# A mixture-of-experts stage with slots of 256 rows, weights loaded per slot, and rows scattered with their number

### What does this kernel compute?

```python
def moe(x, gate_w, gate_b, W1, b1, W2, b2):
    logits = x @ gate_w.T + gate_b
    top = jnp.argmax(logits, axis=-1)
    onehot = jax.nn.one_hot(top, N_EXPERTS, dtype=x.dtype)
    h = jax.nn.relu(jnp.einsum('btd,ehd->bteh', x, W1) + b1)
    y = jnp.einsum('bteh,edh->bted', h, W2) + b2
    return jnp.einsum('bted,bte->btd', y, onehot)
...
x = x + mla_attention(rmsnorm(x, norm1_w), Wq, Wdkv, Wuk, Wuv, Wo, ln_g, ln_b)
x = x + moe(rmsnorm(x, norm2_w), gate_w, gate_b, W1, b1, W2, b2)
```

### Which lines change?

The `to_features` phase is taken out: inside the experts phase ScalarE scales the tokens, TensorE turns a group of four tiles, and the gate matmuls of a group follow the transposes of the next. A slot has 256 rows, 19 slots in all. The hidden matmuls put the inner units on partitions (W1 is the stationary operand), so that the hidden transposes are gone and the bias comes with ScalarE's relu. The 1 MB of W1 for a slot's expert is loaded in each slot. Each scattered row has a 257th column with the token's number; the slot's result is scattered straight to the token's place by that number, and read back with plain loads at the end. The scratch rows are filled from an input tensor in DRAM (with numbers past the tokens) instead of from a zeroed tile.

```diff
-            pool.memset(zero[:], 0.0).then_inc(zeroed, 1)
-            pool.wait_ge(zeroed, 1)
-            slots = NT + NE - 1
-            for s in range(slots):
-                pool.dma_start(scr["sorted"][s * P:(s + 1) * P, :], zero[:]).then_inc(cleared, 16)
-            pool.wait_ge(cleared, slots * 16)
+            part = SORTED // 4
+            for s in range(4):
+                pool.dma_start(scr["sorted"][s * part:(s + 1) * part, :], w["blank"][s * part:(s + 1) * part, :])\
+                    .then_inc(cleared, 16)
+            pool.wait_ge(cleared, 4 * 16)
...
+    HM, ST = DHID // P, 2
+    SLOTS, PER = NT // ST + NE - 1, ST * P
+    GT = 4
...
+    rows, ids = sb("ex_rows", [P, NT, D + 1]), sb("ex_ids", [P, NT])
+    w1 = [sb(f"ex_w1{u}", [P, KD, DHID]) for u in range(2)]
...
+            def load_w(s, u):
+                e = sp.value_load(te[0:1, bass.ds(s, 1)], min_val=0, max_val=NE - 1)
+                sp.dma_start(w1[u][:], w["w1"][:, :, bass.ds(e * DHID, DHID)]).then_inc(w1_in[u], 16)
+
+            sp.wait_ge(slots_ready, 1)
+            for s in range(2):
+                load_w(s, s)
...
+            slots_of(sp, first, step, lambda: None)
+            for u in range(2):
+                sp.wait_ge(ys_st[u], (SLOTS + 1 - u) // 2 * ST * 16)
+            for j in range(NT // GT):
+                sp.dma_start(rows[:, j * GT:(j + 1) * GT, 0:D],
+                             scr["chosen"][j * GT * P:(j + 1) * GT * P, :].rearrange("(a p) d -> p a d", p=P))\
+                  .then_inc(back_in[j], 16)
+            for j in range(NT // GT):
+                sp.wait_ge(summed, j + 1)
+                b, i = divmod(j, NT // B // GT)
+                sp.dma_start(out[b, i * GT * P:(i + 1) * GT * P, :].rearrange("(a p) d -> p a d", p=P),
+                             acc[:, j * GT:(j + 1) * GT, :]).then_inc(written, 16)
+            sp.wait_ge(written, NT // GT * 16)
...
             pool.wait_ge(slots_ready, 1)
+            pool.wait_ge(numbered, 1)
+            pool.wait_ge(scaled, NT)
             for t in range(NT):
-                pool.wait_ge(scaled, t + 1)
                 pool.indirect_dma_start(scr["sorted"][:, :], bass.IndirectOffsetOnAxis(ap=slot[:, t:t + 1], axis=0),
                                         rows[:, t, :], None).then_inc(scattered, 16)
-            for u in range(2):
-                pool.wait_ge(ys_st[u], (SLOTS + 1 - u) // 2 * 16 + YS_AHEAD)
-            for t in range(NT):
-                if t >= BACK:
-                    pool.wait_ge(summed, t - BACK + 1)
-                pool.indirect_dma_start(back[t % BACK][:], None, scr["chosen"][:, :],
-                                        bass.IndirectOffsetOnAxis(ap=slot[:, t:t + 1], axis=0)).then_inc(back_in[t % BACK], 16)
+            for s in range(SLOTS):
+                u = s % 2
+                pool.wait_ge(to_done, s + 1)
+                for a in range(ST):
+                    pool.wait_ge(ys_done, s * ST + a + 1 + AHEAD)
+                    pool.indirect_dma_start(scr["chosen"][:, :], bass.IndirectOffsetOnAxis(ap=to[u][:, a:a + 1], axis=0),
+                                            ys[u][:, a, :], None).then_inc(ys_st[u], 16)
...
+            def features(g):
+                pe.wait_ge(scaled, GT * (g + 1))
+                for k in range(KD):
+                    if g >= 2:
+                        pe.wait_ge(stored, KD * (g - 2) + k + 1)
+                    for a in range(GT):
+                        last = pe.transpose(tr[g % 2][k][:, a * P:(a + 1) * P], rows[:, GT * g + a, k * P:(k + 1) * P],
+                                            ident[:])
+                    last.then_inc(turned, 1)
+
+            def gates(g):
+                pe.wait_ge(stored, KD * (g + 1))
+                for t in range(GT * g, GT * (g + 1)):
+                    for k in range(KD):
+                        last = pe.matmul(pg[:, t * NE:(t + 1) * NE], h_t[:, k, t * P:(t + 1) * P], gw[:, k, :],
+                                         start=k == 0, stop=k == KD - 1)
+                last.then_inc(g_mm, 1)
+
             pe.wait_ge(weights, 16 * len(small))
-            for t in range(NT):
-                for k in range(KD):
-                    last = pe.matmul(pg[:, t * NE:(t + 1) * NE], h_t[:, k, t * P:(t + 1) * P], gw[:, k, :],
-                                     start=k == 0, stop=k == KD - 1)
-            last.then_inc(g_mm, 1)
+            for g in range(NT // GT):
+                features(g)
+                if g:
+                    gates(g - 1)
+            gates(NT // GT - 1)
...
+            def hidden(s, u, count):
+                pe.wait_ge(w1_in[u], count)
+                pe.wait_ge(ht_done, KD * (s + 1))
+                for n in range(HM // 2):
+                    pe.wait_ge(relu, HM * (s - 1) + 2 * (n + 1) + HM)
+                    for m in (2 * n, 2 * n + 1):
+                        for k in range(KD):
+                            last = pe.matmul(ph[n][:, m % 2 * PER:(m % 2 + 1) * PER],
+                                             w1[u][:, k, m * P:(m + 1) * P], ht[u][:, k, :],
+                                             start=k == 0, stop=k == KD - 1)
+                    last.then_inc(h_mm, 1)
...
+            def outputs(s, u):
                 e = expert_of(s)
-                pe.wait_ge(ht_done, 2 * s + 2)
-                for n in range(2):
-                    pe.wait_ge(hid_done, 2 * s + n - 1 + HID_AHEAD)
-                    for k in range(KD):
-                        last = pe.matmul(ph[n][:], ht[u][:, k, :], w1[:, k, bass.ds(e * DHID + n * HH, HH)],
-                                         start=k == 0, stop=k == KD - 1)
-                    last.then_inc(h_mm, 1)
-
-            def turn_hidden(s, u):
-                for n in range(2):
-                    pe.wait_ge(hid_done, 2 * s + n + 1 + HID_AHEAD)
-                    pe.wait_ge(relu, 2 * s + n - 1 + RELU_AHEAD)
-                    for a in range(HM // 2):
-                        last = pe.transpose(pt2[n][:, a * P:(a + 1) * P], hid[u][:, n * HH + a * P:n * HH + (a + 1) * P],
-                                            ident[:])
-                    last.then_inc(t2, 1)
-
-            def outputs(s):
-                e = expert_of(s)
-                pe.wait_ge(relu, 2 * s + 2 + RELU_AHEAD)
-                pe.wait_ge(ys_done, s + YS_AHEAD)
-                for m in range(HM):
-                    last = pe.matmul(py[:, 0:D], hid_t[:, m, :], w2[:, m, bass.ds(e * D, D)], start=m == 0,
-                                     stop=m == HM - 1)
-                last.then_inc(y_mm, 1)
+                pe.wait_ge(relu, HM * (s + 1) + HM)
+                for a in range(ST):
+                    pe.wait_ge(ys_done, ST * (s - 1) + a + 1 + AHEAD)
+                    for m in range(HM):
+                        last = pe.matmul(py[a][:, 0:D], hid_t[u][:, m, a * P:(a + 1) * P], w2[:, m, bass.ds(e * D, D)],
+                                         start=m == 0, stop=m == HM - 1)
+                    last.then_inc(y_mm, 1)
...
+                hidden(s, u, 16 * (m + 2 - u))
                 if one_more:
                     turn_rows(s + 1, 1 - u, 16 * (m + 2))
-                outputs(s - 1)
-
-            def last():
-                turn_hidden(SLOTS - 1, 0)
-                outputs(SLOTS - 1)
+                outputs(s - 1, 1 - u)
...
+            def scale(t):
+                act.activation(rows[:, t, 0:D], acc[:, t, :], ACT.Copy, scale=scale4[:, t:t + 1]).then_inc(scaled, 1)
+
+            def evict(g):
+                for k in range(KD):
+                    act.wait_ge(turned, KD * g + k + 1)
+                    act.activation(h_t[:, k, g * BLK:(g + 1) * BLK], tr[g % 2][k][:], ACT.Identity, bias=0.0,
+                                   scale=wn[:, k:k + 1]).then_inc(stored, 1)
+
+            for g in range(NT // GT):
+                for a in range(GT):
+                    scale(GT * g + a)
+                if g == 1:
+                    act.wait_ge(weights, 16 * len(small))
+                if g:
+                    evict(g - 1)
+            evict(NT // GT - 1)
...
+            def relus(s, u):
+                e = expert_of(s)
+                act.wait_ge(y_mm, ST * (s - 1) + ST)
+                for n in range(HM // 2):
+                    act.wait_ge(h_mm, HM // 2 * s + n + 1)
+                    for m in (2 * n, 2 * n + 1):
+                        act.activation(hid_t[u][:, m, :], ph[n][:, m % 2 * PER:(m % 2 + 1) * PER], ACT.Relu,
+                                       bias=b1[:, bass.ds(e * HM + m, 1)]).then_inc(relu, 1)
...
+            dve.tensor_copy(rows[:, :, D], ids[:]).then_inc(numbered, 1)
+            for t in range(NT):
+                dve.wait_ge(scaled, t + 1)
+                dve.tensor_tensor(acc[:, t, :], acc[:, t, :], x1[:, t, :], ALU.add).then_inc(added, 1)
+            dve.wait_ge(g_mm, NT // GT)
...
```

(141 more changed lines are left out.)

41 lines of the change are left out of this document (9 added, 32 removed).

### What does the profiler show before the change?

How to read it: one execution, slowest core, us unless ns; L and a number is a source line. 1 busy time by engine, 2 the same in 40 slices (tenths; PEclk the granted TensorE clock), 3 DMA queues, 4 the chain that set the end, 5 groups by cost and what they waited for, 6 DMA issues and landing times. The chain is left out here.

```text
span 3395.8 us, 50755 instructions
## 1 busy us (share of the span) xinstructions
PE 2556.3 (75%) x14954; PEld 1513.7 (45%) x14955; DVE 2186.8 (64%) x3720; ACT 1740.4 (51%) x3543; POOL 1218.8 (36%) x864
## 2 busy tenths in 40 slices
PE   5788537777777788726717998998999996629993
PEld 2333227777777677613302333333333331516662
DVE  6665459999999998165437776776777771432222
ACT  3333388887888783231202666766666665301220
POOL 0101137767676776424540221221221322250003
PEclk9999759998998989868856999999999998759997
DMA  3333355656565653512231010110110100431113
GB/s 128 113 115 124 126 116 113 126 114 120 115 132 110 125 108 73 166 38 93 93 108 55 6 55 24 37 55 17 42 55 9 51 6 5 166 121 33 34 32 110
DMA packets 233444, 277.37 MB, mean 82 GB/s; under 512 B 26176, under 2 KB 180416, under 8 KB 228256
## 3 DMA queue, kind: packets, MB, share of 16 engines
q1 hardware_dynamic: 224400, 257.87, 29.1%
q0 software_dynamic: 8848, 17.18, 1.7%
HBM read 179.03 MB, written 95.95 MB: 81 GB/s over the span
## 5 line engine op out<-in xcount | busy, mean ns | idle before, releaser
L1490 DVE TENSOR_REDUCE at_pmx<-at_p 128x1 f32<-128x512 f32 (+3 forms) x1280 | 725.0, 607 | 302.8 <-PE at_p L1346 149.1
L1469 ACT ACTIVATE at_p<-at_p 128x1024 f32<-128x1024 f32 (+3 forms) x640 | 543.9, 893 | 274.0 <-PE at_p L1412 144.7
L875 POOL TENSOR_TENSOR sc_ring<-sc_ring,sc_ct 128x1024 f32<-128x1024 f32 x256 | 560.3, 2188 | 300.4 <-DVE sc_ring L801 300.4
L828 DVE TENSOR_TENSOR_SCAN sc_ring<-sc_ring,sc_inp 128x1088 f32<-128x1088 f32 x256 | 616.6, 2409 | 0.1
L681 PE MATMUL sc_py<-sc_ring,sc_ident 128*128 128x128 f32 x4096 | 560.8, 295 | 4.5 <-POOL sc_ring L875 4.5
L1346 PE MATMUL at_p<-at_k,at_q 96*128 96x512 bf16 (+3 forms) x1280 | 432.6, 367 | 149.5 <-DMA at_v<-scr_v 75.2
L681 PEld LDWEIGHTS sc_py<-sc_ring,sc_ident 128*128 128x128 f32 x4096 | 522.9, 205 | 5.4 <-POOL sc_ring L875 4.7
L665 PE MATMUL sc_inp<-sc_diag,sc_ut 96*128 96x272 bf16 (+4 forms) x1536 | 186.0, 260 | 243.0 <-DVE sc_ring L828 213.0
L1408 PE MATMUL at_p<-at_q,at_k 128*128 128x512 bf16 (+3 forms) x1280 | 358.1, 351 | 9.6 <-ACT at_p L1469 8.6
L1346 PEld LDWEIGHTS at_p<-at_k,at_q 96*128 96x128 bf16 x1280 | 115.8, 98 | 542.7 <-DVE at_pmx L1490 417.4
L732 ACT ACTIVATE sc_ring<-sc_dl,sc_decay 128x256 f32<-128x256 f32 x768 | 335.9, 499 | 0.0
(11 more groups left out here) (235 smaller groups left out, 3735.8 us busy)
## 6 DMA issues: line engine op xcount, KB each, us to landing
sc_ct<-scr_ct SPq DMA_DIRECT2D x32, 1024.0 KB, 7.2
sc_ut<-scr_ut SPq DMA_DIRECT2D x192, 128.0 KB, 5.3
sc_diag<-scr_dg SPq DMA_DIRECT2D x192, 68.0 KB, 5.1
scr_ut<-pj_ut SPq DMA_DIRECT2D x24, 512.0 KB, 3.8
scr_zs<-pj_zs SPq DMA_DIRECT2D x8, 1024.0 KB, 4.5
scr_xc<-pj_xc SPq DMA_DIRECT2D x8, 1024.0 KB, 4.9
scr_dl<-pj_dl SPq DMA_DIRECT2D x8, 1024.0 KB, 4.6
sc_dl<-scr_dl SPq DMA_DIRECT2D x16, 512.0 KB, 8.8
```

The source lines that it names most:

```text
L828: dve.tensor_tensor_scan(flat, flat, inp[b][:, 0:WS], 0.0, ALU.mult, ALU.add).then_inc(scan_done, 1)
L875: pool.tensor_tensor(g, g, own, ALU.mult).then_inc(c_done, 1)
L1469: act.activation(pt[n % 2][:, 2 * s:2 * s + 2, dk * P:], p2[s][:, :, dk * P:], ACT.Exp, scale=float(HD) ** -0.5).then_inc(e_done, 1)
L1490: dve.tensor_reduce(pmx[:, qb % 2, a, j, kc:kc + 1], p1[j % 2][:, 0:width], AX.X, ALU.max)\
```

### How fast was the old version?

| | us |
|---|---|
| median of 3 runs | 3399.32 (3393.08 to 3399.34) |
| the profiled execution's own time | 3397.49 |
| its span | 3395.8 |
| TensorE busy in the span | 2556.3 (75%) |
| first scaling of the features phase (L119) | 2942.4 |
| stretch of the gate matmuls | 2959.91 to 2987.4 |
| scatter: first issue, row tile landed | 2999.08, 3057.3 |
| scatter issues after the first two | one every 1.27 |
| loop: first hidden matmul, last output matmul | 3060.99, 3345.5 |
| gather and final stores | 3348.08 to 3395.8 |
| DVE scaling (L1890) and adding (L1893), busy | 8.5 and 10.8 |

### Faster or slower?

The edit saved 0.97% of the run time.

The changed kernel takes 3364.80 us (median of 4 runs, 3358.90 to 3368.45), the kernel before 3398.26 us (4 runs, 3393.08 to 3399.34): a ratio of 0.9903 (95% interval 0.9885 to 0.9921), 33.5 us less. The profiled execution of the changed kernel has a span of 3366.7 us.

A forecast was written before the change was run, and what follows sets the result against it. The prediction took the last 460 us, behind the attention, to be set by one stage after another. Its terms, 3 + 14 + 5 + 17 - 4 = 35 us off 3399, gave 3364 us, range 3340 to 3389.

The forecast's parts named there:

- End: Gathering and storing after the loop: eight plain loads at 310 GB/s, 27 us plus 5 of latency for 50; 17 us go.
- Scatter: Scatter issues before the loop: without VectorE work there, 32 x 1.27 = 41 us in place of 54; counted as 14 us.
- Loop: Loop over slots: 19 slots of 14.35 us, 273 us in place of 279, 1 us lost at start; 5 us go.
- Router: Features phase and router, fused: TensorE's 37 us behind some 5 us of loads, 42 us for 45; 3 us go.
- Fill: Scratch rows filled from DRAM beside the attention output's loads: twice the bytes moved, costing 4 us.
- The strongest way to the slower side: Loop matmuls stall on relu or weight loads, 3 us a slot, 57 us, giving 3421 us; slower overall given 0.05.

### Why the prediction came out, and where its terms were off

The forecast was 3364 us, and the kernel took 3364.8. That it came within 1 us is luck. The sum held because its misses cancelled, two of them large: the router gave 2.5 us less than forecast and the fill cost 7.8 us more, while the loop gave 4.3 us more and the scatter and the end 1.6 us more each. The part ahead of the changed code, which no term of the sum covers, alone varied by 7.9 us from trace to trace. The main cause of the outcome is the end: the results, scattered to token order inside the loop, are read back by eight plain loads in place of 32 indirect ones. In the profile the end fell from 49.7 to 31.1 us, and with only the indirect loads put back the kernel took 3391.26 us, 26.5 more, with an end of 58.0 us (that is longer than the 49.7 of before too, so the size of the gain is taken from the two kernels' own ends). The scatter ahead of the loop gave 15.6 us more, the loop 9.3, and a slower attention output phase took 11.8 back.

- **End: forecast -17, measured -18.6.** The forecast took plain loads to run the DMA engines full, in 32 us for the 50 of before (its numbers give 18, not 17). That was right in mechanism and size: DMA engines 67% busy at 208 GB/s became 93% busy at 301 GB/s. The limit before was GpSimd's pace of one indirect issue every 1.25 us: each began 0.30 us after the last had ended, and none waited longer for a buffer. With the indirect loads put back the pace of 1.25 us came back too.
- **Scatter: forecast -14, measured -15.6.** The size was right, in part by chance. The forecast put the issues of before at 54 us, where its own lines (7.37, 11.16 and 30 of 1.27) give 57; measured from the first to the last start they fell from 55.8 to 39.3 us, and some 1.7 us more then passed until the first hidden matmul, with 256 rows to be loaded and turned in place of 128. The reason given, that VectorE no longer works beside the issues, is shown for the kernel before: with its scalings moved to ScalarE the stage fell from 63.1 to 47.8 us and no issue was over 1.29 us, and with its first issue put behind the scalings the adds alone held it for 10.76 us. In the changed kernel it does not hold: with adds, with scalings, or with both put back beside the scatter, the issues stayed at 0.96 to 1.29 us and the kernel at 3364.06 to 3367.80 us. With both put back the stage took 51.4 us, so 11.7 of the 15.6 us would have come even if VectorE's work had stayed. The Trainium skill, "SBUF — State Buffer", section "Who interferes with whom", says that a VectorE scaling in a two-port mode and GpSimd, or an add with both inputs in SBUF and a GpSimd instruction that reads SBUF, shut each other out, and that who issues first goes first. The kernel before agrees in that issues were held (7.37 and 11.16 us); the changed kernel, with the same VectorE instructions begun ahead of the first issue, does not show it (1.04 and at most 1.23 us), and the measurement decides. Which difference lifts the hold stays open. Three are ruled out: the place of the tile and who writes it, by runs that changed each of them, and the weight loads that SyncE issues, as with both put back none of them started before VectorE's work was over. Rows of 1028 bytes in place of 1024 and the layout of the other tiles are left and were not tried.
- **Loop: forecast -5, measured -9.3.** A slot of 256 rows took 14.25 us where 14.35 was forecast, and 35 slots of before 279.7 where 279 was: 19 x 14.25 = 270.8, so 8.9 of the 9.3 are in the slots. The forecast rounded the slot up by 0.1 us, 1.9 us in 19 slots, and put 1 us of loss at the start that did not show in the sum: start and tail took 5.0 us in place of 5.4. The weight load in each slot was free: of TensorE's 2.5 us of idle time before the hidden matmuls none was ended by a DMA. Of the gain from leaving out the hidden transposes, the padding took back much: 4864 rows for 4480. (An estimate from the forecast's own terms: 35 x 0.87 = 30 us gained, and 384 rows, three slots of before at 6.9 us, 21 us lost.)
- **Router: forecast -3, measured -0.5.** With the phase of its own gone, the transposes and the gate matmuls were to take TensorE no longer than before. This step failed: the transposes were taken at their old 9.8 us. Before, in a stretch of their own, they ran at a granted clock of 0.95 (mostly at the 2.4 GHz level), at 273 ns each; between the gate matmuls the granted clock stays at 0.50 (1.2 GHz) for 40 us with TensorE 100% busy, they take 421 ns each, and 15.4 us in all (each overlaps the next). That this is the clock, and not the mixing alone, can be seen from three other traces of the changed kernel's variants, one of them with the very same instructions in this stage. There the granted clock rose for 4 to 5 us near the start of the stage (to 0.92 from 2964 to 2967 us in that one), the shortest transposes took 272 ns, the clock fell back to 0.50 while TensorE stayed 100% busy, and the stage took 53.4 to 53.6 us in place of 56.6. With that this term is worth 3.5 to 3.7 us, and 0.5 us without it, in executions of the same instructions; what decides between the two was not found.
- **Fill: forecast +4, measured +11.8.** This step failed by its size. Doubling the bytes was seen; that the four copies of 1.25 MB are issued 0.24 us ahead of the first load, all at once, was not. That load landed after 19.3 us, with the DMA engines 98% busy at 326 GB/s. They were as full in the first 10 us before (91%, 316 GB/s), but there the fill came as 35 stores of 128 KB, one every 0.54 us, and TensorE's first matmul came 5.5 us into the phase in place of 19.3. With the same bytes copied in eight parts, each behind a load, the phase took 58.6 us in place of 65.7 and the kernel 3353.56 us. What the doubled bytes cost by themselves stays open: no run filled from the zeroed tile again.
- **The strongest way to the slower side**, stalls of 3 us a slot on relu or on weights, did not come: a slot has 13.82 us of matmuls and 0.44 of transposes, and they fill its 14.25 us.

The two traces also differ by 3.2 us ahead of the first changed instruction, which no term of the sum could hold.

The transposes in view, before and after (duration ns min/median/max, first and last start us):

```profile
L143 PE MATMUL f_tr<-ident,f_centred x64: 272/273/474, 2943.6 to 2953.8; 128*128 128x128 f32 x64
```

```profile
L1763 PE MATMUL ex_ph<-ident,ex_rows x64: 421/421/472, 2961.8 to 2995.1; 128*128 128x128 f32 x64
```

And their stretches, by granted clock (the figure ahead of the last two), of the kernel before and of the changed one. The second line of the kernel before has the gate matmuls alone, at 0.50:

```profile
2946.00:2954.00 8.00, 7.28 (x54) 6.04 (x53) 6.27 (x23) 7.78 (x14) 0.00 (x0) 0.95 0.00 0
2960.00:2987.00 27.00, 27.00 (x127) 27.00 (x128) 0.00 (x0) 0.00 (x0) 0.00 (x0) 0.50 0.58 245
```

```profile
2975.00:3002.00 27.00, 27.00 (x131) 27.00 (x129) 4.86 (x12) 11.30 (x22) 0.00 (x0) 0.50 0.40 156
```

The changed kernel with 32 scalings more beside the scatter, whose instructions are the same up to there, had a stretch at a higher clock:

```profile
2964.00:2967.00 3.00, 3.00 (x28) 3.00 (x27) 1.88 (x6) 3.00 (x8) 0.00 (x0) 0.92 0.00 0
```

### What carries over to other kernels?

Scatter each result to its final place while the matmuls run, and read it back with wide plain loads: indirect loads in the open tail cost one issue per 1.25 us whatever the DMA engines could do. Issue bulk copies that nobody waits for behind the loads that somebody does: the same bytes cost 7 us less in that order. When two TensorE streams are merged to save a stage, look at the granted clock of each alone first: here the transposes ran at 0.95 alone, the gate matmuls at 0.50, and both mostly at 0.50 together.

### What did the runs show of the hardware that was not expected?

- The same 32 back-to-back VectorE adds held a GpSimd issue for 10.8 to 11.2 us in the kernel before and in two variants of it, and for some 0.3 us in three variants of the changed kernel. Where scalings ran beside the issues in these variants, they took 9.30 us in place of 8.48.
- TensorE 100% busy for 40 us, with gate matmuls of four columns and transposes among them, kept a granted clock of 0.50 in four traces of seven; in the other three it rose for 4 to 5 us and fell back to 0.50 with TensorE 100% busy all the while. Transposes alone, 91% busy, had 0.95.
- After a wait of 3.81 us for a load, matmuls of 256 columns ran at 0.50 for some 6 us, and 32 of them took 10.15 us in place of 7.17.
- The untouched part ahead of the attention's output ended anywhere from 2883.0 to 2890.9 us in eleven traces.
